# First attention in a four-layer kernel: the scores of four heads as one group on four row groups of TensorE

### What is the reference?

```python
# x: 112 tokens x 512; y: 375 context rows x 256; 16 heads of 32
y_dca, y_main = y[:, -16:, :], y[:, :-16, :]
q = ln((x @ Wq + bq) per head);  k = ln((y_main @ Wk + bk) per head);  v = y_main @ Wv + bv
k_dca, v_dca = ln(first half of y_dca @ Wkv_dca + bkv_dca), second half
ctx = softmax(q @ k.T * 32 ** -0.5) @ v + softmax(q @ k_dca.T * 32 ** -0.5) @ v_dca
x = x + ctx @ Wo + bo
# then a selection layer, a second attention and a layer of experts: not touched
```

### Which lines change?

The scores of a group are four products of 32 rows each, on four row groups of TensorE, straight from `q_all`; `qT` and the work that filled it are gone. All four are issued together, once the exponentials of the group before are done. ScalarE takes a group's four exponentials together, then copies of turned heads; the fourth copy of each group from the second on goes to VectorE. Turned heads alternate between two PSUM banks. The spread reciprocals (`rT`) go into the bank of `pv` and VectorE copies them instead of ScalarE. Two large VectorE operations of the dca part read an operand from PSUM that was in SBUF. The second batch's projections, queries and keys and the dca steps have other places in the order.

```diff
         def scores_bank(n):
 
-            return (sbank + (proj if n >= TO_PROJ else [wbank, tbank]))[n % 4]
+            return (sbank + (proj if n // G >= TO_PROJ else [wbank, tbank]))[n % G]
...
+        def pt_bank(n):
+
+            return ptbank if n % 2 == 0 else wbank if n > H + 2 else obank
...
+        def wait_pt_out(eng, n):
+
+            if n > G and n % G == G - 1:
+                eng.wait_ge(pt_by_dve, n // G)
+            else:
+                eng.wait_ge(pt_by_act, n + 1 - max(0, n // G - 1))
...
-                pool.wait_ge(q_affine, Q_AFFINE[b])
-                if b:
-                    pool.wait_ge(scores, (b - 1) * H + G * c + G)
-                pool.tensor_tensor(qT[:, G * c:G * c + G, :], q_all[:, b, c, :].unsqueeze(1).broadcast_to([P, G, S]),
-                                   head_rows[:, :].unsqueeze(2).broadcast_to([P, G, S]), ALU.mult).then_inc(q_ready, 1)
...
-                    if not ahead and h == 0:
-                        normalise_last_keys()
-                    if ahead and h >= 12:
-                        queries(h - 12, b + 1)
...
                 act.wait_ge(pts, n + 1)
                 if n % G == 0 and n >= 2 * G:
                     act.wait_ge(pvs, n // G - 1)
-                act.activation(probsT[:, (n // G) % 2, :, n % G, :], ptbank[0:KR, 0:KT * S].rearrange("p (t s) -> p t s", t=KT), ACT.Copy).then_inc(pt_done, 1)
-
-            def take_rT(i, src):
-
-                if i:
-                    act.wait_ge(o_done, i)
-                act.activation(rT[:, :], src, ACT.Copy).then_inc(rT_out, 1)
...
-            for b in range(B):
-                for h in range(H):
-                    n = b * H + h
-                    ahead = b + 1 < B
-                    if n < HEADS - 1:
-                        exp(n + 1)
-                    if n >= 1:
-                        pt_out(n - 1)
-                    if n % G == 1 and n >= 5:
-                        take_rT(n // G - 1, ptbank[:, KT * S:KT * S + S])
...
+            square(0, 1)
+            exp(1)
+            pt_out(0)
+            exp(2)
+            exp(3)
+            square(1, 1)
+            pt_out(1)
+            pt_out(2)
+            square(2, 1)
+            take_values(0, 1)
+            pt_out(3)
+            square_last()
+            for i in range(1, GROUPS):
+                exp(G * i)
+                exp(G * i + 1)
+                if i == 3:
+                    chunk(1, 1)
+                if i == GROUPS - 1:
+                    pt_out(G * i)
+                exp(G * i + 2)
+                if i == GROUPS - 1:
+                    pt_out(G * i + 1)
+                exp(G * i + 3)
+                if i == 1:
+                    take_values(2, 1)
+                    take_tokens(1)
+                if i == 2:
+                    last_keys_affine()
+                    square(KT, 1)
+                    take_values(1, 1)
+                if i < GROUPS - 1:
+                    pt_out(G * i)
+                if i == 2:
+                    chunk(0, 1)
+                if i == 4:
+                    last_exps()
+                    chunk(3, 1)
+                if i == 5:
+                    last_probs_out()
+                if i < GROUPS - 1:
+                    pt_out(G * i + 1)
+                if i == 3:
+                    chunk(2, 1)
+                pt_out(G * i + 2)
 
...
             def max_(n):
 
-                dve.wait_ge(scores, n + 1)
+                dve.wait_ge(scores, n // G + 1)
...
+            def pt_out(n):
+
+                i = n // G
+                dve.wait_ge(pts, n + 1)
+                if i >= 2:
+                    dve.wait_ge(pvs, i - 1)
+                dve.tensor_copy(probsT[:, i % 2, :, n % G, :], pt_bank(n)[0:KR, 0:KT * S].rearrange("p (t s) -> p t s", t=KT)).then_inc(pt_by_dve, 1)
+
             def o_out(i):
 
                 b, g = i // NG, i % NG
                 dve.wait_ge(pvs, i + 1)
-                dve.wait_ge(rT_out, i + 1)
-                if i == GROUPS - 2:
-                    dve.tensor_tensor(o_part[:, :], obank[:, 0:S], rT[:, :], ALU.mult).then_inc(o_done, 1)
-                    dve.wait_ge(o_done, i + 1)
-                    dve.tensor_tensor(oT[:, b, g, :], o_part[:, :], oD[:, b, g, :], ALU.add).then_inc(oT_ready, 1)
-                    return
+                link(dve.tensor_copy(rT[:, :], obank[:, S:2 * S]))
                 dve.tensor_tensor(oT[:, b, g, :], obank[:, 0:S], rT[:, :], ALU.mult).then_inc(o_done, 1)
...
             def last_keys_own():
 
                 dve.wait_ge(d_by_act, D_KEYS_AFFINE)
-                dve.tensor_tensor(kd_own[:, :, :, :], kdT[:, :, :].unsqueeze(2).broadcast_to([P, NG * B, G, ND]),
+                dve.tensor_tensor(kd_own[:, :, :, :], wbank[:, 0:NG * DR].rearrange("p (g k) -> p g k", k=ND).unsqueeze(2).broadcast_to([P, NG * B, G, ND]),
...
+            for i in range(GROUPS):
+                max_(G * i)
+                if i == 5:
+                    last_sums()
+                max_(G * i + 1)
+                if i > 1:
+                    pt_out(G * i - 1)
+                if i == 0:
+                    unit(0, 1)
+                max_(G * i + 2)
+                max_(G * i + 3)
+                if i == 0:
+                    unit(1, 1)
+                    variances(0, 1)
+                    unit(2, 1)
+                    tnorm.apply(dve, 1, x_all[:, 1, :], xn[:, :]).then_inc(xn_ready, 1)
+                    variances(1, 1)
+                    centre_last_keys()
+                if i == 2:
+                    unit(KT, 1)
+                if i == 4:
+                    last_shift()
+                if i == 6:
+                    last_out(0)
+                if i == 7:
+                    add_last(1, 0, 2)
+                    x_out(0)
+                if i:
+                    o_out(i - 1)
+                if i == 1:
+                    last_variances()
+                    variances(2, 1)
+                if i == 2:
+                    last_keys_own()
+                    variances(KT, 1)
+                if i == 3:
+                    queries_out(1)
+                if i == 6:
+                    last_out(1)
+                group_sums(i)
+                if i == 6:
+                    add_last(0, 0, NG)
+                if i == 7:
+                    add_last(1, 2, 3)
+            pt_out(HEADS - 1)
...
-            def score(n):
-                b, h = n // H, n % H
-                if n in (2, 3):
-                    pe.wait_ge(keys_ready, NG)
-                if n == TO_PROJ:
-                    for i in range(2):
-                        pe.wait_ge(proj_out[i], proj_use(B, 0))
-                if n >= 4:
-                    pe.wait_ge(exps, n - 3)
-                if h % G == 0:
-                    pe.wait_ge(keys_ready, b * NG + h // G + 1)
-                    if n == 0:
-                        pe.wait_ge(q_affine, Q_FIRST)
-                    else:
-                        pe.wait_ge(q_ready, b * NG + h // G)
-                pe.matmul(scores_bank(n)[0:S, 0:NM], qT[:, h, :], keysT[:, h // G, :], start=True, stop=True).then_inc(scores, 1)
-
-            def group_rT(i, dst):
-
-                pe.wait_ge(rsums, i + 1)
+            def score(i):
+
+                b, g = i // NG, i % NG
+                pe.wait_ge(keys_ready, NG if b == 0 else b * NG + g + 1)
+                pe.wait_ge(q_affine, b + 1)
+                if i == TO_PROJ:
+                    for k in range(2):
+                        pe.wait_ge(proj_out[k], proj_use(B, 0))
+                if i:
+                    pe.wait_ge(exps, G * i)
+                else:
+                    pe.wait_ge(d_by_dve, D_OWN_VALUES)
                 for j in range(G):
-                    ins = pe.matmul(dst[HD0 * j:HD0 * j + HD0, :], rsum[:, j:j + 1].broadcast_to([S, HD0]), ident[0:S, 0:S], start=True, stop=True)
-                return ins
+                    rows = slice(HD0 * j, HD0 * j + HD0)
+                    ins = pe.matmul(scores_bank(G * i + j)[0:S, 0:NM], q_all[rows, b, g, :], keysT[rows, g, :], start=True, stop=True)
+                ins.then_inc(scores, 1)
 
             def pt(n):
 
                 pe.wait_ge(exps, n + 1)
-                if n:
-                    pe.wait_ge(pt_done, n)
-                else:
+                if n == 0:
                     pe.wait_ge(q_affine, 1)
                     pe.wait_ge(set_up, MADE + 3)
-                i = n // G - 1
-                if n % G == 0 and i >= 0:
-                    group_rT(i, ptbank[:, KT * S:KT * S + S])
-                if n % G == 1 and i >= 0:
-                    pe.wait_ge(rT_out, i + 1)
+                if n >= 2:
+                    wait_pt_out(pe, n - 2)
+                if n == H + 3:
+                    pe.wait_ge(keys_ready, B * NG)
+                if n % 2 and n // G and n <= H + 2:
+                    pe.wait_ge(o_done, n // G)
                 for t in range(KT):
```

(251 more changed lines are left out.)

101 lines of the change are left out of this document (3 added, 98 removed).

### What did one profiled run look like?

The page is one execution under the profiler, slowest core; times in us unless marked ns, Lnnn a source line. Parts: engine busy times, 40 slices in busy tenths (PEclk is TensorE's granted clock), DMA queues, the critical chain, the costliest instruction groups (busy, mean ns, idle before and its releaser), DMA issues. The chain is left out here.

```text
span 373.2 us, 6320 instructions; the slowest of 8 cores (370.2 to 373.2 us)
## 1 busy us (share of the span) xinstructions
PE 355.4 (95%) x2243; PEld 277.3 (74%) x2243; DVE 235.4 (63%) x517; ACT 196.4 (53%) x644; POOL 137.5 (37%) x170
## 2 busy tenths in 40 slices
PE   8999999999999988989999999999899989999996
PEld 3645546666577767878888878888689879999974
DVE  5565655376347876659776696658576266998600
ACT  2255447857236746758566665567344152675300
POOL 2044476999025453314455373214002042500000
PEclk9999999999999999999999999999999999999999
DMA  7989950000000007300810030102039653000000
GB/s 163 325 213 262 209 103 2 3 0 2 2 1 3 0 2 207 131 2 4 278 58 2 0 112 3 56 0 86 29 89 302 274 177 128 2 0 3 2 24 25
DMA packets 16773, 30.62 MB, mean 82 GB/s; under 512 B 4531, under 2 KB 5171, under 8 KB 16742
## 3 DMA queue, kind: packets, MB, share of 16 engines
q1 hardware_dynamic: 16308, 30.04, 27.8%
q10 hardware_dynamic: 434, 0.18, 0.3%
HBM read 29.75 MB, written 0.46 MB: 81 GB/s over the span
## 5 line engine op out<-in xcount | busy, mean ns | idle before, releaser
L1120 POOL TENSOR_TENSOR a_msq<-a_msq,a_eps 125x4 f32<-125x4 f32 (+1 forms) x32 | 12.6, 394 | 80.4 <-ACT a_squares L1161 80.3
L1122 POOL TENSOR_TENSOR a_root<-a_msq,neg_half 125x4 f32<-125x4 f32 (+1 forms) x32 | 34.6, 1081 | 2.5
L1161 ACT ACTIVATE a_squares<-a_proj 125x128 bf16<-125x128 f32 (+1 forms) x112 | 29.7, 290 | 9.0 <-PE a_proj L1542 8.9
L1359 DVE TENSOR_TENSOR a_probsT_lo<-a_pt,a_probsT_hi 125x336 fp32r<-125x336 f32 x30 | 15.0, 500 | 18.5 <-ACT a_probsT_hi L1192 18.4
L1192 ACT ACTIVATE a_probsT_hi<-a_pt 125x336 fp32r<-125x336 f32 x30 | 14.1, 471 | 23.1 <-PE a_m L1542 20.3
L1328 DVE TENSOR_TENSOR a_kn<-a_proj,a_root 125x512 f32<-125x512 f32 (+1 forms) x28 | 19.3, 688 | 9.4 <-POOL a_root L1122 9.2
L1161 ACT ACTIVATION_READ_ACCUMULATOR a_squares<-a_proj 125x1 f32 (+1 forms) x112 | 24.7, 223 | 0.0
L785 PEld LDWEIGHTS a_pt<-ident,a_probs 112*125 112x125 f32 x96 | 14.1, 187 | 10.9 <-issue 4.8
L387 ACT ACTIVATE a_probsT<-a_pt 125x336 f32<-125x336 f32 x32 | 14.5, 453 | 14.6 <-PE a_pt L785 14.5
L1183 ACT ACTIVATE a_probs<-a_s,a_nmax 112x375 f32<-112x375 f32 x30 | 17.7, 591 | 5.6 <-DVE a_nmax L1347 5.6
L1572 PE MATMUL a_t<-ident,a_kn 125*128 125x125 f32 (+1 forms) x116 | 17.2, 270 | 2.6 <-DVE a_keysT_lo L1341 2.3
(11 more groups left out here) (476 smaller groups left out, 1140.8 us busy)
## 6 DMA issues: line engine op xcount, KB each, us to landing
pre_wq_loaded<-in_L_xattn_Wq SPq DMA_DIRECT2D x4, 1024.0 KB, 12.8
a_wo_loaded<-in_L_xattn_Wo SPq DMA_DIRECT2D x4, 1024.0 KB, 7.8
pre_late_w_gate_loaded<-in_L_ffn_W_gate SPq DMA_DIRECT2D x1, 2752.0 KB, 15.6
pre_late_w_up_loaded<-in_L_ffn_W_up SPq DMA_DIRECT2D x1, 2752.0 KB, 21.4
f_w_down_loaded<-in_L_ffn_W_down SPq DMA_DIRECT2D x1, 2560.0 KB, 11.4
pre_wk_loaded<-in_L_xattn_Wk SPq DMA_DIRECT2D x4, 512.0 KB, 10.0
a_wv<-in_L_xattn_Wv SPq DMA_DIRECT2D x4, 512.0 KB, 5.0
a_wq<-in_L_xattn_Wq SPq DMA_DIRECT2D x1, 1024.0 KB, 10.4
```

The costliest lines, as they stand in the source:

```text
L1122: pool.tensor_tensor(root[0:rows, m % 4, :], msq[0:rows, m % 4, :], neg_half[0:rows, :].broadcast_to([rows, G]), ALU.pow).then_inc(roots, 1)
L1161: ins = act.activation(squares[0:rows, m % 4, cols], unit_bank(m)[0:rows, cols], ACT.Square, scale=SCALE, accum_out=msq[0:rows, m % 4, j:j ...
L1359: dve.tensor_tensor(probsT[1][:, :, n % G, :].bitcast(FP32R), pt_bank(n)[0:KR, 0:KT * S].rearrange("p (t s) -> p t s", t=KT), probsT[0][:, ...
```

### What were the times without the change?

| | us |
|---|---|
| median of 3 runs | 375.76 |
| profiled execution, its own time | 374.97 |
| its span on the slowest core (core 7) | 373.2 |
| TensorE (PE) busy | 355.4 (95%) |
| VectorE (DVE) busy | 235.4 (63%) |
| ScalarE (ACT) busy | 196.4 (53%) |
| GpSimd (POOL) busy | 137.5 (37%) |

### Did it help?

The kernel now needs 2.5% more time.

The kernel became slower: 387.83 us, the median of 4 runs (383.89 to 390.0), against 375.73 us before, also the median of 4. The ratio is 1.0249, 95% interval 1.021 to 1.0289.

What follows compares the result with a forecast made beforehand. TensorE was taken to bound the first attention. Removing 11 to 13 us of its work, with 2 to 4 us taken back for waits, left a gain of about 9 us: 366.5 us, range 362 to 371.

Steps and rivals of the forecast that it cites:

- 11 to 13 us less TensorE work: First attention: overlapping row groups cut a group's eight score passes by 1.3 to 1.6 us, 11 to 13 over 8 groups.
- 2 to 4 us of new waits: First attention: TensorE waiting at the new handovers, mainly in the second batch, takes back 2 to 4 us of the gain.
- a granted clock of 1.00 in the kernel before: First attention: TensorE busy 10.00 and 9.97 of 10 us in two stretches, at the full granted clock.
- waits for a group's exponentials: First attention: the next group's scores wait for all four exponentials, 3.1 us together, making a cycle of about 5 us.
- the waits in the second batch: Second batch: TensorE's own work falls to about the cycle's 5 us, so it waits; first-batch projections fill it.
- The way to a slower kernel that was named: Scores: no row-group overlap, 2.44 us per group kept, about half a microsecond idle each; about 380 us; slower overall 0.08.

### Why was the prediction wrong?

The forecast was 366.5 us, faster, by a sum: 11 to 13 us less TensorE work, 2 to 4 us of new waits. The kernel took 387.83 us.

- **The main cause: TensorE's granted clock falls to half behind gaps that the change opens, and stays there for 4 to 18 us.** The step that failed is the 2 to 4 us taken back for waits: the prediction read a granted clock of 1.00 in the kernel before, counted a wait as idle time alone and priced all work behind it at that clock. With all larger gaps covered by dummy products, on an order that shortens the longest, the same row-group kernel kept a clock of 0.997 or more on all cores and took 370.84 us, and the kernel before, run beside it, 376.08 us, a ratio of 0.985. The time lost is about half of that spent low: in the change core 5, at a mean clock of 0.955 over 382.1 us, spent about 34 us at half level (2 x 0.045 x 382.1), core 0, at 0.995 over 367.7 us, about 4, and their spans differ by 14.4 us, close to half of the 30 us between them.
- **What opened the longest gap was one place in VectorE's order.** The transposes of head 9 need a PSUM bank that comes free when VectorE has taken the second group's output; the two instructions that take it stood behind a query centring of 3 us, and TensorE idled 2.54 us. With these two moved ahead of the centring alone, TensorE idled 0.80 us there and the kernel took 376.81 us. The prediction spoke of waits for a group's exponentials and didn't look for waits on a bank that transposes and outputs now share.
- **A gap costs twice, as idle time and as slow work behind it.** Behind the 2.54 us of the change the granted clock fell to 0.50 on all eight cores. The Trainium skill, "TensorE: Matmul & The Clock Gate", section "HAM oscillation — how this bites in real kernels", tells of a kernel that goes back to the low clock at each wait for its data; the traces here agree for this gap, with that 0.50.
- **The removed work was right.** The scores of the first four heads take 0.85 us instead of 2.44; over 8 groups of that size it is 12.7 us, within the 11 to 13 forecast. The Trainium skill, "TensorEngine Tiling (Array Packing)", section "Theoretical Speedup", allows up to 4 times for 32 rows; measured were 2.9 times (2.44 / 0.85).
- **The waits were mis-sized, apart from the clock.** From the first score to the next layer's first product TensorE was idle 1.7 us before (76.27 less 74.58 busy). With the two output instructions moved ahead, on a core that kept the full clock, it was idle 9.9 us (first line before, second line with them moved; length of the stretch, then PE busy):

```profile
31.43:107.70 76.27, 74.58 (x545) 44.27 (x545) 41.06 (x88) 41.62 (x121) 48.72 (x29) 1.00 0.27 60
30.39:99.83 69.44, 59.50 (x542) 36.94 (x542) 42.93 (x100) 37.20 (x107) 42.11 (x22) 1.00 0.25 58
```

  That is 8.2 us more, against the 2 to 4 taken back, and the change's own order adds 1.7 at the long gap. The place was wrong as well. The prediction expected the waits in the second batch, with projections to fill TensorE in the first; 5.4 of the 9.9 us lie ahead of the second batch's first scores. Three of the waits on that core (the scores at 65.42 are the second batch's first):

```profile
42.57 1.98 PE L733 MATMUL a_proj<-a_wv,pre_ctxT_loaded 128*125 128x512 f32 x4 [1.22 <-ACT a_vals L357]
...
58.30 0.56 PE L790 MATMUL a_s<-a_keysT,a_q_all 32*112 32x359 f32 x2 [0.89 <-ACT a_vals L357]
...
65.42 0.56 PE L790 MATMUL a_s<-a_keysT,a_q_all 32*112 32x359 f32 x2 [0.56 <-issue]
```

  Work in the stretch fell by 15.1 us (74.58 less 59.50), some 12.7 of it from scores and 1.9 from a values product of the dca part that now lies ahead of the first score. So even at full clock the sum would have come out above 366.5 us: 0.985 of 375.73 is 370.1, inside the forecast range of 362 to 371 at its slow end, and with the change's own order and its 1.7 us an estimated 371.8.
- **The way to a slower kernel that was named, row groups that don't overlap, was not the one that came.** They overlap: 0.85 us for four heads instead of 2.44.

What stays open: why a fall lasts 4 us on one core and 14 to 18 on another of the same program, once 41 with the longest gap filled. With the scores on all 128 rows, or issued three times on 32, falls lasted about 4 and at most 7 us: they ended sooner where TensorE had more products to do. No run took that apart further.

### What carries over to other kernels?

When a change takes work from an engine whose granted clock can fall, as TensorE's did here, list the gaps that it opens and price them as idle time and as slower work behind them; on eight cores the unluckiest one sets the time. Before moving a copy in one engine's order, ask which bank it frees and who waits for that bank. Where a gap can't be closed, products that nobody reads cost little if they end with the wait: at the full clock, the time from the first score to the next layer was about 69.4 us with them and without. Covering the gaps turned a ratio of 1.0249 into 0.985 here, together with moving one pair of VectorE instructions, which alone gave 1.0054.

### What did the runs show of the hardware?

- The granted clock can stay at half while TensorE's record is busy throughout: on core 5 of the change from 86 to 102 us (4.00 of 4.00 us busy at 0.50). A full busy share doesn't show that the clock is back.
- A wait of 1.84 us, put into the kernel before, was followed by a fall on three cores of eight and by none on the other five, in one execution of one program.
- Closing one gap can move the fall to the next: with only the longest filled, six cores fell 5 to 10 us later than in the change, behind gaps of 0.89 and 1.13 us that in the change no fall had followed on cores 0 and 7.
